# Keys and values of a grouped-query layer made ahead of the expert stage, with another order of the late router work

## What was changed

Keys and values of the grouped layer are computed for all 16 batches behind the cross-attention: seven batches in slots 32 to 37, nine after the router's totals. ScalarE scales the context rows and keeps the results in SBUF; GpSimd stores them to DRAM during the expert stage; SyncE loads them again, four batches ahead, in the grouped layer. There the statistics, scaling, turning and projection of the context are gone, and the input's turn moves to the place where keys and values stood. The load of `wkv2` moves to the start. The late router steps change their slots and order, the centring of late rows moves from GpSimd to VectorE, the first loads are reordered, and the gates' last steps move behind the barrier.

```diff
@@ attention: slots from 27 on
+            LATE = 27
+            def early_keys(t):
+                return [] if router is None else router.keys_in[t] if t in router.keys_in else []
+            def last_keys():
+                return range(sum(len(n) for n in router.keys_in.values()), B)
...
@@ TensorE
+                    def turn_keys(n):
+                        pe.wait_ge(M["cx_ok"], n + 1)
+                        if n >= 4:
+                            pe.wait_ge(M["kv_moved"], n - 3)
+                        for c in range(C):
+                            ins = nc.tensor.transpose(S[n % 4][:, c * P:(c + 1) * P], ctx_scaled[:, n % 2, c * P:(c + 1) * P], ident[:])
+                        ins.then_inc(M["cx_turned"], 1)
+                    def keys_values(n):
+                        if n == 0:
+                            pe.wait_ge(M["p_ok"], N)
+                            pe.wait_ge(M["wkv_ok"], C)
+                            turn_keys(0)
+                        if n + 1 < B:
+                            turn_keys(n + 1)
+                        pe.wait_ge(M["cxT_ok"], n + 1)
+                        for k in range(2):
+                            for c in range(C):
+                                nc.tensor.matmul(S[n % 4][:, k * P:(k + 1) * P], wkv2[:, c, k * P:(k + 1) * P], ctx_turned[:, n % 2, c, :],
+                                                 start=(c == 0), stop=(c == C - 1))
+                        for c in range(C):
+                            ins = nc.tensor.matmul(S[n % 4][:, D:2 * D], ctx_turned[:, n % 2, c, :], wkv2[:, c, D:2 * D],
+                                                   start=(c == 0), stop=(c == C - 1))
+                        ins.then_inc(M["kv_full"], 1)
...
                         if pair_out(t) is not None:
                             rows_out(pair_out(t))
+                        if LATE <= t < N + 1:
+                            routed_results(t)
+                            routed_turns(t)
+                        if t >= N + 1:
+                            routed_turns(t)
+                            routed_results(t)
+                        for n in early_keys(t):
+                            keys_values(n)
                     if router is not None:
                         router.totals(pe, claim_home(pe, ("rt", 0))).then_inc(full(("rt", 0)), 1)
+                        for n in last_keys():
+                            keys_values(n)
@@ ScalarE
+                    def keys_values(n):
...
+                        if n + 1 < B:
+                            ctx_turn(n + 1)
+                        if n + 2 < B:
+                            ctx_rows(n + 2)
+                        act.wait_ge(M["kv_full"], n + 1)
+                        nc.scalar.activation(kv_kept[:, n, :], S[n % 4][:, :], ACT.Copy).then_inc(M["kv_moved"], 1)
@@ GpSimd
                         for q in routed("stats", t):
-                            router.centre(pool, link, q)
+                            if q < router.ON_VECTOR:
+                                router.centre(pool, nc.gpsimd, link, q)
+                            elif q + 1 < B // 2:
+                                router.late_rstd(pool, link, q)
+                        if router is not None and t + 1 == router.slots["stats"][-1]:
+                            router.late_rstd(pool, link, B // 2 - 1)
                         for k in routed_sets("place", t):
                             router.scatter(pool, k)
@@ Router
-                "logits": [26, 26, 28, 28, 32, 32, 34, 36],
+                "logits": [26, 26, 28, 28, 30, 32, 34, 36],
...
-            sets = [(0, 4), (4, 4), (8, 4), (12, 2), (14, 2)]
+            sets = [(0, 4), (4, 4), (8, 2), (10, 2), (12, 2), (14, 2)]
             set_slots = {
-                "rank": [26, 28, 32, 34, 36],
-                "choose": [27, 29, 32, 34, 36],
-                "count": [28, 30, 33, 35, 37],
-                "place": [28, 30, 33, 35, 37],
+                "rank": [26, 28, 30, 32, 34, 36],
+                "choose": [27, 29, 30, 32, 34, 36],
+                "count": [28, 30, 31, 33, 35, 37],
+                "place": [28, 30, 31, 33, 35, 37],
             }
+            ON_VECTOR = 5
+            keys_in = {32: [0], 33: [1], 34: [2], 35: [3, 4], 36: [5], 37: [6]}
...
             def first_loads(self, sp):
                 sp.wait_ge(M["tables"], 1)
-                for j in range(2):
-                    load_up(sp, j)
-                    load_down(sp, j)
+                load_up(sp, 0)
                 sp.wait_ge(M["tables"], 2)
                 sp.wait_ge(M["scattered"], 16 * 2 * B)
-                for j in range(2):
-                    load_rows(sp, j)
+                load_rows(sp, 0)
+                load_rows(sp, 1)
+                load_up(sp, 1)
@@ expert stage
             def _(sp):
+                load_down(sp, 0)
+                load_down(sp, 1)
                 for j in range(NBLK):
...
+            @block.gpsimd
+            def _(pool):
+                for b in range(B):
+                    pool.wait_ge(M["y_ok"], 2 * b + 1)
+                    nc.gpsimd.dma_start(kv_dram[b], kv_kept[:, b, :]).then_inc(kv_stored, 16)
+                pool.wait_ge(kv_stored, 16 * B)
@@ grouped layer
+            @block.sync
+            def _(sp):
+                for b in range(B):
+                    if b >= 4:
+                        await_done(sp, "pv1", b - 4)
+                    sp.dma_start(kv_in[:, b % 4, :], kv_dram[b]).then_inc(ld_kv[b % 4], 16)
...
                     if now:
                         turn(t, 0)
-                    if after_now:
-                        keys_values(t + 1)
+                    if is_batch(t + 2):
+                        turn_in(t + 2)
                     if now:
                         turn(t, 1)
                     if before_now:
                         turn_mid(t - 1)
-                    if is_batch(t + 2):
-                        turn_in(t + 2)
...
@@ grouped layer, ScalarE
-                    if after_now:
-                        values(t + 1)
+                    if is_batch(t + 2):
+                        in_copy(t + 2)
                     if now:
                         turned_copy(t, 1)
                     if before_now:
                         mid_copy(t - 1)
-                    if is_batch(t + 2):
-                        in_copy(t + 2)
```

## The program it belongs to

```python
# layer 0: self-attention, cross-attention, then a mixture of 8 experts, 2 for each row
x = x + mha(ln(x), ln(x));  x = x + mha(ln(x), ln(ctx))
h = ln(x);  vals, idx = top_k(h @ rw.T + rb, 2);  gates = softmax(vals)
x = x + sum_k gates_k * (gelu(h @ fc1[idx_k] + b1) @ fc2[idx_k] + b2)
# layer 1: the 10 rows with the highest score attend to ctx and are replaced
# layer 2: grouped-query attention, 16 query heads, 4 key heads of 64, rotary positions, gated MLP
h = rms(x, ln1);  kv = rms(ctx, ln1)
q = rope(h @ Wq);  k = rope(kv @ Wk);  v = kv @ Wv
x = x + softmax(q @ k.T / 8 + mask) @ v @ Wo
x = x + (silu(rms(x, ln2) @ Wg) * (rms(x, ln2) @ Wu)) @ Wd
# layer 3: cross-attention to ctx with ternary weights
```

## Baseline

| what | value |
|---|---|
| median of three runs | 1501.04 us |
| profiled execution, its own time | 1496.81 us |
| span of its records | 1495.0 us |
| TensorE busy (matmul) | 1302.4 us, 87% |
| VectorE, ScalarE, GpSimd busy | 673.8, 621.7, 399.7 us |
| grouped layer, 920 to 1240 us | TensorE busy 317.46 of 320 us, granted clock 1.00 |
| experts, 430 to 660 us | TensorE busy 229.90 of 230 us, DMA 330 GB/s |

### One profiled run, no edit

How to read it: one execution, slowest core, us unless ns; L and a number is a source line. 1 busy time by engine, 2 the same in 40 slices (tenths; PEclk the granted TensorE clock), 3 DMA queues, 4 the chain that set the end, 5 groups by cost and what they waited for, 6 DMA issues and landing times. The chain is left out here.

```text
span 1495.0 us, 34284 instructions
## 1 busy us (share of the span) xinstructions
PE 1302.4 (87%) x13938; PEld 1059.7 (71%) x13938; DVE 673.8 (45%) x1410; ACT 621.7 (42%) x1444; POOL 399.7 (27%) x517
## 2 busy tenths in 40 slices
PE   3899999974399999997578759999999999878997
PEld 1566666653389999995366647888888888656665
DVE  3576777763321000003265145645545454335666
ACT  1444544420245445552222115655546555425442
POOL 5223335145100000003360024433424333142200
PEclk9999999986699999997786679999999999989999
DMA  9900000001589999994500000000000000000000
GB/s 352 403 2 2 2 2 2 2 38 49 183 287 325 333 323 328 334 324 129 205 27 2 2 1 2 1 2 2 1 2 1 2 2 1 1 1 2 16 16 30
DMA packets 83324, 139.67 MB, mean 93 GB/s; under 512 B 5344, under 2 KB 63712, under 8 KB 83040
## 3 DMA queue, kind: packets, MB, share of 16 engines
q1 hardware_dynamic: 78816, 128.07, 24.3%
q0 software_dynamic: 3072, 8.39, 1.6%
q10 hardware_dynamic: 1280, 1.01, 0.2%
HBM read 108.36 MB, written 29.10 MB: 92 GB/s over the span
## 5 line engine op out<-in xcount | busy, mean ns | idle before, releaser
L1344 ACT ACTIVATE w_ca<-scores,fc1b 128x128 f32<-128x128 f32 x312 | 113.9, 367 | 139.7 <-PE scores L1300 119.8
L873 ACT ACTIVATE reg<-scores 128x1024 f32<-128x1024 f32 x96 | 93.0, 1021 | 152.4 <-PE scores L663 147.0
L1300 PEld LDWEIGHTS scores<-reg 128*128 128x128 f32 x1248 | 147.9, 195 | 5.0 <-issue 2.7
L1300 PE MATMUL scores<-reg 128*128 128x128 f32 x1248 | 148.6, 278 | 2.2 <-issue 1.1
L943 DVE TENSOR_REDUCE reg<-scores 128x8 f32<-128x1024 f32 x96 | 113.0, 1219 | 66.7 <-PE scores L653 62.0
L1310 PE MATMUL bank<-reg,w_ca 128*128 128x256 f32 x624 | 141.1, 379 | 0.3 <-DVE small L1358 0.3
L2042 ACT ACTIVATE reg<-reg,mx 128x128 f32<-128x128 f32 x256 | 99.2, 389 | 83.8 <-DVE mx L2222 83.5
L1310 PEld LDWEIGHTS bank<-reg,w_ca 128*128 128x128 f32 x624 | 115.6, 190 | 14.5 <-DVE small L1358 0.3
L1367 DVE TENSOR_TENSOR reg<-bank,reg 128x256 f32<-128x256 f32 x39 | 16.6, 425 | 239.7 <-PE bank L1310 227.1
L2131 POOL TENSOR_TENSOR reg<-reg,rden 128x512 f32<-128x512 f32 x64 | 66.6, 1041 | 210.6 <-DVE rden L2227 210.6
L1958 PE MATMUL scores<-reg 128*128 128x128 f32 x1024 | 122.3, 279 | 0.5 <-ACT reg L2065 0.5
(11 more groups left out here) (258 smaller groups left out, 2293.4 us busy)
## 6 DMA issues: line engine op xcount, KB each, us to landing
reg<-in_fc SPq DMA_DIRECT2D x78, 1024.0 KB, 7.6
expert_rows<-reg SPq DMA_DIRECT2D x36, 480.0 KB, 14.6
reg<-expert_rows SPq DMA_DIRECT2D x39, 128.0 KB, 5.9
expert_rows<-reg SPq DMA_DIRECT2D x39, 128.0 KB, 6.8
xres<-in_x SPq DMA_DIRECT2D x1, 2048.0 KB, 11.5
ctxr<-in_ctx SPq DMA_DIRECT2D x1, 2048.0 KB, 8.4
w_l<-in_w_l SPq DMA_DIRECT2D x2, 1024.0 KB, 11.8
out<-xres SPq DMA_DIRECT2D x8, 256.0 KB, 2.5
```

Of the source, the lines that this page charges most:

```text
L873: ins = nc.scalar.activation(PT2[:, t % 2, 2 * half:2 * half + 2, :, :, :].rearrange("p r s c q -> p (r s c q)"), scores4[:, 2 * half:2 * ...
L1300: ins = nc.tensor.matmul(S[n % 4][:, 0:P], up_w8[j % 2][:, c, f * P:(f + 1) * P], xbT[:, j % 2, c, :], start=(c == 0), stop=(c == C - 1))
L1344: nc.scalar.activation(h1[:, j % 2, f, :], S[n % 4][:, 0:P], ACT.Gelu, bias=fc1b[:, bass.ds(e * FC + f, 1)]).then_inc(M["fc1_free"], 1)
```

## A guess before measuring

TensorE was taken to bound the grouped layer, busy 99% of a 26.4 us slot. Terms of 2 + 1 + 2.7 - 1, about 5 us, took 1501 to 1496 us, range 1486 to 1508.

## On the chip

The edit cost 2.0% of the run time.

The changed kernel took 1531.71 us (median of eight runs, 1525.59 to 1537.17), the kernel before 1501.03 us (eight runs): ratio 1.0198, 95% interval 1.0175 to 1.0221. It is 30.7 us slower; 1496 us were forecast.

What follows compares the result with a forecast made beforehand.

Steps and rivals of the forecast that it cites:

- the sum: Whole kernel: gains of 2, 1 and 2.7 us less 1 us, about 5 us, taking 1501 to 1496 us.
- The grouped layer would give back almost none of the 37 us of TensorE work removed there: Grouped layer: 2.3 us a batch removed, but the third turn stays where it is and TensorE idles about 2 us.
- Only the first slots gain, 2 us: Grouped layer: the first slots alone get faster by the removed work, 2 us in all.
- Nothing was priced in cross-attention: Cross-attention: the prediction gave no cost for the change there; its added 37 us lay between cross-attention and experts.
- The keys and values begin near 345 us and end near 391, hidden but for a few us: Before the experts: 37 us from near 345 us, then a 3 to 4 us barrier; experts near 395, gain 1 us.
- The late router order brings 7 us by the rows centred sooner and 6 us by rows loaded ahead of the weights: Before the experts: about 7 us sooner past GpSimd's scatters, some 6 us off the 19.12 us wait; start near 383 possible.
- The engine, kept busy, comes to the first expert block at full clock and saves 2.7 us there: First expert block: TensorE arrives at full clock, 3.8 instead of 6.49 us, a gain of 2.7 us.
- The stores of keys and values fit into the expert stage: Expert stage: stores add 4 MB to 88, some 5%, and fit, costing 1 us at worst.
- The named way to be slower, keys and values at half clock: Before the experts: keys and values take 74 us, experts start late, kernel about 1512 us; slower overall given 0.19.

## Looking back

### Why the prediction was wrong

The kernel became 30.7 us slower, ratio 1.0198, and a gain of 5 us was forecast. Two causes of nearly equal size carry most of it in the profiles, and neither was in the sum: 13.6 us in the grouped layer, by a lower TensorE clock, and 13.5 us in cross-attention, by small operations and one scaling of weights added to GpSimd. A third, 11.9 us of keys and values that are not hidden before the experts, was in it and too small. The late router order gives 3.5 us back. In timed runs, putting matmuls back into the grouped slots gained 9.9 us, leaving out GpSimd's operations 7.3, both together 17.9, and leaving out the making of keys and values 7.5.

- **The grouped layer would give back almost none of the 37 us of TensorE work removed there: right, and not enough.** It was argued that the third turn of the probabilities waits for ScalarE's chain, so that the removed matmuls leave TensorE idle for 2 us in each slot. The third turn starts 3.66 us after the first in both kernels, and the idle times are 0.56 and 1.44 us. The step that failed is the silent next one, that idle time costs nothing. With it the granted clock is 0.94 in every second slot, and that slot takes 28.08 instead of 26.45 us. Shown by adding as many matmuls again that nobody reads: clock 1.00, 26.6 us in every slot between the first and the last, the stage 389.5 instead of 401.4 us, the kernel 1521.86 instead of 1531.71 us. The Trainium skill says in "TensorE: Matmul & The Clock Gate", Part 1, "A second HAM failure mode: psum-queue depth-cycling", that in a bf16 kernel which cycles through PSUM banks, frequent short idle times between groups of matmuls made the clock go back and forth between its two levels; the float32 slots here, 0.94 and 1.00 in turn, agree.
- **Only the first slots gain, 2 us: wrong.** The first grouped slot took 17.6 us before (887.98 to 905.53) and 20.1 after. With the unread matmuls it took 17.6 again, so at full clock nothing was gained there either.
- **Nothing was priced in cross-attention: wrong.** The diff put four small operations on GpSimd for each group of the context, 1.6 us of work, which move the rows behind them from 0.1 to 1.9 us after the end of `rstd`, and one scaling of 3.1 us behind the last group. They stand ahead of rows and sums that VectorE waits for, and TensorE waits for VectorE's maxima behind that. The delay grows to 7.8 us over three groups and with the scaling to 12.9 us one slot later, before any key or value is made. With them left out, a constant in their place, the 26th scores are back at 256.3 us (256.9 before the change, 269.8 with it) and the first expert turn at 404.7 instead of 418.2 us.
- **The keys and values begin near 345 us and end near 391, hidden but for a few us: wrong size.** They began at 363.6 and ended near 413.8. The last scores of cross-attention were already 16.5 us late (332.37 against 315.87): the 12.9 us of delay, and 3.6 us more in the slots with the new router order. And the early seven stand in TensorE's order between the steps of the router's chain: without them the totals come 55.0 us after the last scores of cross-attention, with them 63.5. The nine behind the totals add 3.4 us. A barrier of 3 to 4 us behind them was nearly right: 4.44.
- **The late router order brings 7 us by the rows centred sooner and 6 us by rows loaded ahead of the weights: the first nearly right, the second wrong.** Alone in the kernel before, the late order shortens the router's chain by 6.1 us. The rows loaded ahead of the weights bring 1.1 us instead of 6, because the wait moved from the rows to the barrier, and the slots before the chain lose 3.7 us. That makes 3.5 us at the experts and 0.24% in timed runs (ratio 0.9976, 0.9964 to 0.9988).
- **The engine, kept busy, comes to the first expert block at full clock and saves 2.7 us there (3.8 us instead of 6.49): wrong.** It took 5.33 us, 1.2 less than before. The 4.44 us at the barrier lie between the busy engine and the block.
- **The stores of keys and values fit into the expert stage: right.** It took 290.6 us against 290.4.
- **The named way to be slower, keys and values at half clock, did not come about:** the clock was 0.84 and 0.96 in the two stretches where they are made.

A profile is one execution, and this explains why the profiles' differences are not those of the timed runs: 36.9 us between the two spans is 30.7 us, plus the 4.2 us by which the profiled execution before lay below its median and the 2.0 us by which the one after lay above. The changed kernel's runs spread over 11.6 us, the earlier kernel's over 6.6. Why they spread is open; in the profiles, the layer of ten rows alone takes 201.5 to 206.5 us from kernel to kernel, though none of the edits changes its work, and the delay by the small operations is 8.1 us in two profiles and 5.1 in a third, of the same work.

Open, too, is a part of the sum. The three gains in timed runs, 9.9, 7.3 and 7.5 us, make 24.7 us; the loss and what the late order gives back make some 33 us (30.7 and 2.8). With the two first causes undone together, 11.2 us over the kernel before are left (1513.85 against 1502.66), more than the keys and values explain by their own timed run. Leaving out the 3.1 us scaling alone gained nothing in the timed runs, though its profile gained 3.9 us at the experts. Why the 3.7 us in the late slots are lost with the new order was not tried.

### What to carry to other kernels

Work taken from a nearly full TensorE is worth something only if what it waits for next also moves, and the new idle time can cost clock: look which wait the removed matmuls hid, and what the granted clock is in other stages of the same kernel where TensorE waits a little in each slot. When a change moves work, price its small preparations too, on the engine that gets them: 1.6 us of GpSimd operations in front of something awaited, three times, delayed TensorE by 7.8 us, and 4.2 MB of stores off the path cost the expert stage 0.2 us. A gap in TensorE's record is not free room if the chain that made the gap passes through TensorE again: in a queue served in order, the filler delays the chain (here by 8.5 us).

### What the runs showed of the hardware

- 2 us of idle time in a slot of 26.4 us, in two pieces of 0.56 and 1.44 us, went with a clock of 0.94 in every second slot and 1.00 in the others. Where matmuls filled them (26.01 of 26.57 us busy) it was 1.00, as in the kernel before (26.23 of 26.44).
- A loss of 1.57 us on GpSimd in one group (the bias sums start at 137.41 instead of 135.84 us) became 2.6 us at TensorE's next scores (146.82 against 144.25), because the longer wait was followed by slower matmuls: the 32 turned scores behind it took 2.09 us at a granted clock of 0.50 instead of 1.17 us at 0.98.
